# Seven opening products of 512 columns replaced by twenty-eight of 128 columns with half as many standing columns

## The chip, the cores and the metric

The kernel runs on one core of a Trainium2 chip. The metric is the device time of one execution in microseconds; lower is better. Before the change three runs took 174.32, 175.28 and 175.54 us, with a median of 175.28 us.

## What is computed

A gated cross-attention block, followed by a gated feed-forward block, over x of 4 x 1024 rows with 256 features (f32) and a context of 4 x 64 rows. Cut to what matters:

```
def attn(ix, ctx, W, b):
    ex, ec = ix @ W.T + b, ctx @ W.T + b
    a = softmax(einsum('bld,bmd->blm', ex, ec))
    return einsum('blm,bmd->bld', a, ctx)

def ffn(x, wg, wu, wd):               # integer weights times 1/127, hidden size 768
    h = silu(x @ wg.T) * (x @ wu.T)
    return h @ wd.T

x = x + tanh(g_xattn) * attn(layernorm(x), ctx, W, b)
x = x + tanh(g_ffn)   * ffn(layernorm(x), w_gate, w_up, w_down)
```

## The kernel before, in words

The 4096 rows are 32 tiles of 128 rows, taken in nine blocks of 2, 2, 4, 4, 4, 4, 4, 4 and 4 tiles (BLOCK_TILES). The order of work on every engine is written out by hand; engines meet through semaphores only. Each block passes through scores against the keys (`score`), softmax on VectorE and ScalarE, the product with the context (`attend`), a layer norm, and the feed-forward part: `gate_up` (gate and up products, L1023), SiLU on ScalarE, the product h on VectorE (L748), its split into two f16 halves on ScalarE and GpSimd (L380, L506), and `down` (L1037). While block k is in its feed-forward part, the attention of blocks k+2 and k+3 is slipped in between. These parts are full of TensorE products.

Ahead of the blocks stands a prologue, and the change is at its very start. The reference multiplies both x and the context by W; the kernel folds the two into one matrix, W with itself, called `gram`. So on TensorE's queue the order is:

1. `pe.wait_ge(warm_set, 1)`: VectorE has filled the constant tile `warm` (128 x 256 f32, read as 128 x 512 f16; L776).
2. `keep_warm(7, att_ps[1])` (L1068, its product at L1065): seven products of the constant tile with itself, 128 standing columns and 512 streamed ones, into a bank whose content nobody reads.
3. The wait for the load of W (`W_in`), then `gram_half` (L1045): five products over 257 or 258 columns or one column in f32. The trace has two pieces of each, ten in all, since an f32 product is done in two passes.
4. The bias product (L1079), one more `keep_warm` product, the first keys (L1087, L1059), the scores of the first two blocks (L929), and then further small products, with `keep_warm(2, ...)` and `keep_warm(3, ...)` between them at L1095 and L1098.

ScalarE copies `gram` out of its bank (L407) before the keys can be made, and later casts the weights to f16 (L399). All loads are issued by SyncE at the start without waiting for any engine; W comes first.

In the profile's rows "PE" is a product and "PEld" the load of its standing operand. Each product has its own load, also where the operand stays the same.

```
def keep_warm(n, bank):
    for _ in range(n):
        mm(bank[:], warm[:].bitcast(F16)[:, 0:P], warm[:].bitcast(F16), start=True, stop=True)

pe.wait_ge(warm_set, 1)
keep_warm(7, att_ps[1])
pe.wait_ge(W_in, 16)
gram_half(0, 0, hi=D + 1)
```

Of the kernel before, what the change touches and what calls it, by code (L numbers as in the profile page):

```python
# [7 lines left out]
F16 = mybir.dt.float16  # L8
# [6 lines left out]
P = 128  # L15
# [26 lines left out]
def gated_cross_attention_and_ffn(nc, x, x_T, ctx_T_in, ctx_m_in, W_laid, w_gate, w_up, w_down,  # L42
                                  w_gate_low, w_up_low, w_down_low, shape, out):
    B, S, D, M, HID = shape
# [10 lines left out]
    with ExitStack() as stack:  # L55
        def sb(name, shape, dt):
            return stack.enter_context(nc.sbuf_tensor(name, shape, dt))

        def psum(name):
            return stack.enter_context(nc.psum_tensor(name, [P, 512], F32))  # L60
# [87 lines left out]
        warm = sb("warm", [P, BLOCK // 2], F32)  # L148
# [10 lines left out]
        att_ps = [psum("att_ps0"), psum("att_ps1")]  # L159
# [759 lines left out]
        def _(pe):  # L919
            mm = nc.tensor.matmul  # L920
# [142 lines left out]
            def keep_warm(n, bank):  # L1063
                for _ in range(n):
                    mm(bank[:], warm[:].bitcast(F16)[:, 0:P], warm[:].bitcast(F16), start=True, stop=True)  # L1065

            pe.wait_ge(warm_set, 1)
            keep_warm(7, att_ps[1])  # L1068
            pe.wait_ge(W_in, 16)
            gram_half(0, 0, hi=D + 1)  # L1070
            pe.wait_ge(w_mean_set, 1)
# [126 lines left out]
            with pe.If(weights_are_wide(pe)):  # L1198
                pe.wait_ge(out_free, TILES)
                pe.wait_ge(wf_ready, 3)  # L1200
                with pe.Fori(0, TILES) as t:
# [12 lines left out]
                    for c in range(HC):  # L1214
                        last = mm(out_ps[0][:, 0:D], h32[:].rearrange("p c n -> p (c n)")[:, c * P:(c + 1) * P], wdF_T[:, c],
                                  start=(c == 0), stop=(c == HC - 1))
# [58 lines left out]
```

## Time and profile before

| | |
|---|---|
| median of 3 runs | 175.28 us |
| the three runs | 174.32, 175.28, 175.54 us |
| the profiled execution, whole | 174.86 us |
| its span, first to last instruction | 173.1 us |
| TensorE products busy | 163.8 us (95%) |
| VectorE, ScalarE, GpSimd busy | 119.1, 117.5, 94.5 us |
| mean granted TensorE clock | 0.996 |

Busy times are of the one profiled execution, and shares are of its span. A time in a row counts from the first instruction. The granted clock is a share of full speed, 2.4 GHz; TensorE has two levels, 2.4 and 1.2 GHz.

### The profile page before, as it was taken

Reading aid. Unit: us, or ns where it says so; the run is one execution under the profiler, and the core shown is the slowest. Engines: PE = TensorE matmul, PEld = TensorE weight load, DVE = VectorE, ACT = ScalarE, POOL = GpSimd, SP = SyncE. Lnnn points to the kernel's source line nnn. Section 1 sums busy time; section 2 is a strip of 40 time slices with the busy share of each in tenths; the row PEclk is TensorE's granted clock in tenths of the full one; section 3 lists DMA queues with packets and bytes.
Section 4 is the critical chain, followed back from the end, with each engine's and each line's share of the span. In section 5 each row is a group of like instructions: output and inputs, shape, how many; then the busy total and the mean of one; then the engine's idle time right before and its main releaser. Section 6 shows DMA issues by size and latency. Waiting matters only on the chain.

```text
span 173.1 us, 3231 instructions
## 1 busy us (share of the span) xinstructions
PE 163.8 (95%) x1071; PEld 107.7 (62%) x1071; DVE 119.1 (69%) x315; ACT 117.5 (68%) x252; POOL 94.5 (55%) x217
## 2 busy tenths in 40 slices
PE   7999897999999999999999999999999999999980
PEld 3868686777665484548564865476557545753660
DVE  2859979767976997589738983898499534853440
ACT  3454996985986776977697788678876178426510
POOL 2100538864369577556784767278546865606620
PEclk9999999999999999999999999999999999999998
DMA  5999999940020082106120523042404320620012
GB/s 173 348 310 300 408 409 408 423 158 0 0 71 24 0 123 82 69 4 121 31 120 4 110 43 127 0 82 46 146 4 79 73 90 4 121 121 0 0 31 94
DMA packets 21344, 20.59 MB, mean 119 GB/s; under 512 B 16080, under 2 KB 17360, under 8 KB 21328
## 3 DMA queue, kind: packets, MB, share of 16 engines
q1 hardware_dynamic: 21328, 20.39, 37.7%
q8 instruction: 9, 0.15, 0.4%
q14 instruction: 7, 0.06, 0.1%
HBM read 12.39 MB, written 4.19 MB: 96 GB/s over the span
## 4 chain that ended last, share of the span: by engine, by line
PE 67%; ACT 14%; DVE 9%; POOL 5%; issue 3%; DVEq 0%; POOLq 0%
PE gate_ps L1023 19%; PE up_ps L1023 18%; PE out_ps L1037 16%; DVE h L748 3%; PE att_ps L985 3%; ACT hhi L380 3%; POOL hlo L506 3%; ACT silu L374 2%; PE att_ps L1065 2%; PE out_ps L942 2%; ACT probs L327 2%; DVE y_sb L760 1%; DVE row_lo L735 1%; PE gate_ps L1045 1%; ACT row_hi L364 1%
## 5 line engine op out<-in xcount | busy, mean ns | idle before, releaser
L506 POOL TENSOR_TENSOR hlo<-h,hhi 128x512 f16<-128x512 f32 (+1 forms) x54 | 59.8, 1112 | 42.6 <-ACT hhi L380 42.5
L748 DVE SCALAR_TENSOR_TENSOR h<-up_ps,silu 128x512 f32<-128x512 f32 (+1 forms) x54 | 34.0, 629 | 31.3 <-ACT silu L374 31.0
L380 ACT CAST hhi<-h 128x512 f16<-128x512 f32 (+1 forms) x54 | 30.7, 568 | 22.6 <-DVE h L748 22.6
L1037 PE MATMUL out_ps<-wd_T,hhi 128*128 128x256 f16 x180 | 40.6, 273 | 1.3 <-POOL hlo L506 1.3
L1037 PE MATMUL out_ps<-wd_T,hlo 128*128 128x256 f16 x180 | 40.5, 273 | 0.0
L374 ACT ACTIVATE silu<-gate_ps 128x512 f32<-128x512 f32 (+1 forms) x54 | 29.4, 546 | 14.4 <-PE up_ps L1023 14.4
L1023 PE MATMUL gate_ps<-xhi,wg_T 128*128 128x512 f16 (+1 forms) x108 | 29.6, 356 | 1.1 <-ACT xhi L369 0.5
L1023 PE MATMUL up_ps<-xlo,wu_T 128*128 128x512 f16 (+1 forms) x108 | 29.6, 355 | 0.0
L1023 PE MATMUL gate_ps<-xlo,wg_T 128*128 128x512 f16 (+1 forms) x108 | 29.6, 355 | 0.0
L1023 PE MATMUL up_ps<-xhi,wu_T 128*128 128x512 f16 (+1 forms) x108 | 29.5, 355 | 0.0
L1037 PEld LDWEIGHTS out_ps<-wd_T,hhi 128*128 128x128 f16 x180 | 17.6, 98 | 6.2 <-POOL hlo L506 3.0
L1037 PEld LDWEIGHTS out_ps<-wd_T,hlo 128*128 128x128 f16 x180 | 17.6, 98 | 2.9
L1023 PEld LDWEIGHTS up_ps<-xlo,wu_T 128*128 128x128 f16 x108 | 10.6, 98 | 10.2
L1023 PEld LDWEIGHTS gate_ps<-xlo,wg_T 128*128 128x128 f16 x108 | 10.6, 98 | 10.2
L1023 PEld LDWEIGHTS up_ps<-xhi,wu_T 128*128 128x128 f16 x108 | 10.5, 97 | 10.2
L355 ACT ACTIVATE xn<-xs,shift,rsqrt 128x256 f32<-128x256 f32 x26 | 15.4, 596 | 0.6 <-POOL shift L553 0.6
L760 DVE SCALAR_TENSOR_TENSOR y_sb<-out_ps,out_coef,xs 128x256 f32<-128x256 f32 x30 | 12.4, 471 | 4.4 <-PE out_ps L1037 4.4
L1023 PEld LDWEIGHTS gate_ps<-xhi,wg_T 128*128 128x128 f16 x108 | 9.0, 98 | 10.3 <-issue 5.2
L327 ACT ACTIVATE probs<-scores,neg_max 128x64 f32<-128x64 f32 x32 | 10.8, 339 | 1.6 <-DVE neg_max L647 1.5
L704 DVE SCALAR_TENSOR_TENSOR xs<-att_ps,attn_coef,xs 128x256 f32<-128x256 f32 x28 | 11.6, 475 | 0.0
L720 DVE BATCH_NORM_STATS2 stats<-xs 128x6 f32<-128x256 f32 x32 | 11.4, 412 | 0.0
L593 DVE BATCH_NORM_STATS2 stats<-xs 128x6 f32<-128x256 f32 x32 | 11.4, 411 | 0.0
(151 smaller groups left out, 222.3 us busy)
## 6 DMA issues: line engine op xcount, KB each, us to landing
xs<-in_x SPq DMA_DIRECT2D x7, 512.0 KB, 11.1
xT<-in_x_T SPq DMA_DIRECT2D x7, 512.0 KB, 11.8
out_y<-y_sb SPq DMA_DIRECT2D x6, 512.0 KB, 2.6
wg_int<-in_w_gate SPq DMA_DIRECT2D x1, 768.0 KB, 17.4
wu_int<-in_w_up SPq DMA_DIRECT2D x1, 768.0 KB, 18.1
wd_int<-in_w_down SPq DMA_DIRECT2D x1, 768.0 KB, 18.9
xs<-in_x SPq DMA_DIRECT2D x2, 256.0 KB, 3.2
xT<-in_x_T SPq DMA_DIRECT2D x2, 256.0 KB, 4.4
```

The costliest lines, as they stand in the source:

```text
L327: last = nc.scalar.activation(probs[:, h, j], scores[:, h, j], ACT.Exp, bias=neg_max[:, h, j:j + 1], accum_out=prob_sum[:, h, j:j + 1])
L355: nc.scalar.activation(xn2[:, j], x_tile(FIRST[a] + j), ACT.Identity, bias=shift[:, 1, j:j + 1], scale=rsqrt[:, 1, j:j + 1]).then_inc(xn2_ ...
L374: nc.scalar.activation(silu[:, c % 2, 0:n], gate_ps[c % 2][:, 0:n], ACT.Silu, scale=1.0 / (LN_SCALE * QUANT)).then_inc(gate_free, 1)
L380: nc.scalar.copy(hhi[:, c, 0:n], h32[:, c, 0:n]).then_inc(hhi_ready, 1)
L506: nc.gpsimd.tensor_tensor(hlo[:, c, 0:n], h32[:, c, 0:n], hhi[:, c, 0:n], ALU.subtract).then_inc(hlo_ready, 1)
L593: v.bn_stats(stats[:, half, at + j], x_tile(FIRST[k] + j)).then_inc(bn1_done, 1)
L704: last = v.scalar_tensor_tensor(out=x_tile(FIRST[a] + j), in0=banks[j if a == 0 else pair][:, (0 if a == 0 else j % 2 * D):(D if a == 0 el ...
L720: last = v.bn_stats(stats[:, 1, j], x_tile(FIRST[a] + j))
L748: v.scalar_tensor_tensor(out=h32[:, c, 0:n], in0=up_ps[c % 2][:, 0:n], scalar=H_SCALE / (LN_SCALE * QUANT), in1=silu[:, c % 2, 0:n], op0=A ...
L760: v.scalar_tensor_tensor(out=y_sb[:, k % 2, j * D:(j + 1) * D], in0=y_bank(k, j)[:, y_cols(k, j)], scalar=out_coef[:, 0:1], in1=x_tile(FIR ...
L1023: last = mm(bank[:, 0:w].rearrange("p (j t) -> p j t", t=P), w_T[:, d, c * P:(c + 1) * P], half[:, k % 2, 0:BLOCK_TILES[k], d], start=(n = ...
L1037: last = mm(y_bank(k, j)[:, y_cols(k, j)], half[:, c, j * P:(j + 1) * P], wd_T[:, c], start=(c == 0 and n == 0 and first), stop=(c == HC - ...
```

## The change

The seven opening products become 28. Each of the seven is cut into four parts of 128 streamed columns, and each part has 64 standing columns (M = 64) in place of 128, so that it writes 64 partitions of the bank. The other calls of `keep_warm` stay as they are.

```diff
+            def keep_warm_narrow(n, bank, width):
+                for _ in range(n):
+                    for at in range(0, 512, width):
+                        mm(bank[0:M, at:at + width], warm[:].bitcast(F16)[:, 0:M], warm[:].bitcast(F16)[:, at:at + width], start=True, stop=True)
+
             pe.wait_ge(warm_set, 1)
-            keep_warm(7, att_ps[1])
+            keep_warm_narrow(7, att_ps[1], P)
             pe.wait_ge(W_in, 16)
```

TensorE's queue at the start of the program, before (-) and after (+); "warm" is the constant tile, a size is of the output, and lines below L1063 move by five:

```order
 L918 UNCONDITIONAL_BRANCH
-L1065 MATMUL att_ps<-warm 128x512 x7
+L1070 MATMUL att_ps<-warm 64x128 x28
 L1045 MATMUL gate_ps<-W_rows 128x257
 L1045 MATMUL gate_ps<-W_rows 128x258
 L1045 MATMUL gate_ps<-W_rows 128x1
 L1045 MATMUL gate_ps<-W_rows 128x258 x2
```

Only the opening is replaced; what follows stands in the same order, and so does everything on the other engines.

## Rows read from the trace of the kernel before

**Rows 1.** The page: engines, and slices of a fortieth of the span
```profile
PE 163.8 (95%) x1071; PEld 107.7 (62%) x1071; DVE 119.1 (69%) x315; ACT 117.5 (68%) x252; POOL 94.5 (55%) x217
...
PE   7999897999999999999999999999999999999980
...
PEclk9999999999999999999999999999999999999998
```

**Rows 2.** Chain that ended last, first 17.7 us: start us, length us, what
```profile
1.17 3.17 PE att_ps L1065 x7
4.34 2.06 PE gate_ps L1045 x10
7.03 0.48 ACT gram L407
7.56 0.66 PE up_ps L1087 x4
...
9.78 0.89 PE gate_ps L929 x8
...
16.25 1.46 ACT wg_T L399 x2
```

**Rows 3.** Timeline, TensorE products, 1.1 to 8.6 us
```profile
1.17 3.17 PE L1065 MATMUL att_ps<-warm 128*128 128x512 f16 x7 [1.17 <-DVE warm L776]
4.13 2.27 PE L1045 MATMUL gate_ps<-W_rows 128*128 128x257 f32 x10
```

**Rows 4.** Timeline, products of L1045, cut at 4.13, 4.4 and 5.9 us
```profile
4.13 0.52 PE L1045 MATMUL gate_ps<-W_rows 128*128 128x257 f32 x1
...
4.13 0.74 PE L1045 MATMUL gate_ps<-W_rows 128*128 128x257 f32 x2
...
5.59 0.82 PE L1045 MATMUL gate_ps<-W_rows 128*128 128x258 f32 x3
```

**Rows 5.** Line L1065, both stretches: duration ns min/median/max, first and last start
```profile
L1065 PE MATMUL att_ps<-warm x8: 376/634/634, 1.2 to 6.6; 128*128 128x512 f16 x8
L1065 PEld LDWEIGHTS up_ps<-warm x5: 98/98/153, 10.4 to 11.8; 128*128 128x128 f16 x5
L1065 PE MATMUL up_ps<-warm x5: 379/379/379, 10.5 to 12.0; 128*128 128x512 f16 x5
```

**Rows 6.** Timeline, TensorE products, 10.4 to 10.8 us
```profile
10.51 0.59 PE L1065 MATMUL up_ps<-warm 128*128 128x512 f16 x2
```

**Rows 7.** Lines L929 and L959, to 20 us: duration ns min/median/max
```profile
L929 PEld LDWEIGHTS gate_ps<-key_T,xT x8: 192/192/192, 9.6 to 10.3; 128*128 128x128 f32 x8
L929 PE MATMUL gate_ps<-key_T,xT x8: 275/275/275, 9.6 to 10.4; 128*128 128x64 f32 x8
...
L959 PEld LDWEIGHTS att_ps<-ident,probs x4: 108/108/113, 11.2 to 13.4; 128*64 128x64 f32 x4
```

**Rows 8.** Timeline, weight loads, 1.1 to 5 us
```profile
1.58 0.15 PEld L1065 LDWEIGHTS att_ps<-warm 128*128 128x128 f16 x1 [0.28 <-issue]
...
3.71 1.41 PEld L1045 LDWEIGHTS gate_ps<-W_rows 128*128 128x128 f32 x5 [0.28 <-DMA W_rows<-in_W]
```

**Rows 9.** Windows: busy us of each engine, granted clock, DMA share, GB/s
```profile
1.17:4.13 2.96, 2.96 (x7) 1.23 (x8) 0.47 (x3) 1.23 (x3) 0.81 (x3) 1.00 0.80 229
4.41:15.15 10.74, 10.52 (x67) 8.30 (x66) 7.63 (x35) 4.07 (x17) 0.79 (x3) 1.00 1.03 308
46.00:168.00 122.00, 121.29 (x764) 73.95 (x764) 84.03 (x186) 85.71 (x167) 75.72 (x155) 1.00 0.24 60
```

## The prediction, made before the run

> **What bounds the kernel now.** I read the page first. TensorE is busy for 163.8 of 173.1 us, and nearly every slice stands at nine tenths or more; the few below it are in the first quarter and at the very end [rows 1]. The stretch from 46 to 168 us is TensorE work almost without a gap (121.29 us of 122.00) [rows 9]. So whatever delays the opening is not made up later, unless another engine's fixed work absorbs it. The reader is to see that the edit touches only the first slice.
>
> Then the chain that ended last. It begins with the seven opening products (3.17 us from 1.17), goes on with the ten pieces of the products of W with itself (L1045, 2.06 us), then ScalarE's copy of the result, the key products, the scores, and ScalarE's weight casts at 16.25 us [rows 2]. The opening products are thus on the path. They are so only by position: the load of W_rows lands in time for the weight load of L1045 to start at 3.71 [rows 8], while the product of L1045 starts at 4.13, behind the seventh opening product [rows 3]. If the opening were shorter, at most 4.13 - 3.71 = 0.42 us could be won before W bounds instead.
>
> Third, the clock, since it is all that the opening products can be there for: their output is never read. The page prints a full clock in every slice, the first too [rows 1]. The durations say otherwise. An opening product takes 634 ns; the same instruction at 10.5 us takes 379 [rows 5]. Start to start it is (4.13 - 1.17) / 7 = 0.423 us in the opening [rows 3] and 0.59 - 0.38 = 0.21 us at 10.5 us [rows 6]. That is a factor of two, the lower and the higher of the two levels, 1.2 and 2.4 GHz. I take the durations, and read the 1.00 of the first slices as the absence of a record. The rise lies inside L1045. Its first piece (257 columns) takes 0.52 us, its second ends at 4.13 + 0.74 = 4.87, and late in the group three pieces take 0.82 us with 0.38 for the last, so 0.22 us each [rows 4]. From 1.17 to 4.13 the engine had been busy for 2.96 us of 2.96 [rows 9], on products that fill all 128 standing columns.
>
> **The change part by part.**
>
> *Streaming of the opening.* Seven times 512 columns go, 28 times 128 come: the same 3584 columns. At the step of the half clock 128 columns take 0.423 / 4 = 0.106 us, so 28 x 0.106 = 2.96 us, against 7 x 0.423 = 2.96. Difference 0.
>
> *Twenty-one more weight loads.* Each product has a load of its own, before (1071 of each [rows 1]) and after. In the opening each load begins with the product before it (1.58, [rows 8]) and lies beside it. In question is whether a load fits beside only 0.106 us of product. The trace has no 64-column load in f16. The nearest rows are the scores (L929): eight products of 64 columns in f32 go by in 0.89 us, 0.111 each [rows 2], with a load of 192 ns and a product of 275 ns [rows 7]. So a load's duration is mostly latency, loads and products overlap, and the pace there is that of loading 128 f32 columns. A 64-column f32 load takes 108 ns [rows 7]. My estimate from these: at full clock 64 columns pace at half of 0.111, 0.056 us; at half clock 0.111 for f32, and less for f16. The upper value gives 28 x 0.111 = 3.11, +0.15 us; f16 gives 0. I take 0, since the new products are f16 as the old ones are. The far bound from above is a load in no way beside its product: the 0.15 us of the opening's f16 load [rows 8] on each, 28 x 0.15 = +4.2 us. From below it is the 0.42 us that W leaves.
>
> By the Trainium skill ("TensorE: Matmul & The Clock Gate", section "Weight-path perf modes — Fast Weight Load (FWL) and DoubleRow") the fast load is only used when all 128 columns stand and the type is not FP32, so the narrow load loses it; that rule speaks against the change. The page's section on LDWEIGHTS gives columns / 1.2 in ns, an estimate of 53 ns for 64, still below the product's step, and then the sum stays as it is. No row here shows a narrow f16 load.
>
> *Sequencing.* The 42 added instructions are issued on TensorE's queue alone. The scores show a load and a product each 0.111 us [rows 2], close to the 0.106 wanted; at 0.111 it is again +0.15. I take 0.
>
> *What is queued behind.* The wait on W and L1045. Nothing else is moved: other engines' order is the same, and none waits for the opening's output. The bank att_ps1 is next used by products of the same queue. There is no added wait.
>
> *The clock.* This has no row of before: no stretch there goes from half to full clock on half-filled columns. If what counts is that products run, the new opening is as busy as the old one and the rise stays where it was: 0. If it counts how much of the array works, it doesn't (below). I take 0, because the stretch of the scores, with 64 columns streamed per 0.111 us, that is 0.056 us of streaming in each 0.111, holds the full clock; partial use of the engine does not by itself lose it. That shows how it holds and not how it rises, and so the other answer keeps a good share.
>
> By the Trainium skill (the same page, section "What's actually happening") the default is the lower level, and being busy, not a number of matmuls, releases it. By that rule 28 back-to-back products are worth seven long ones and nothing is added; the factor of two in the rows agrees. The page says nothing of standing columns, so it doesn't settle the rival.
>
> *Sum.* 0 + 0 + 0 + 0 on the profiled execution's 174.86 us (173.1 of span and 1.8 around it). That run lies 0.42 under the median of 175.28, and the three runs spread over 1.22 us. The change applied to the median gives 175.3.
>
> **The rivals.**
>
> *A. The clock rises later, because 64 standing columns work half the array* (slower). Place: L1045 and the products behind it. In the trace the clock rose inside L1045, just after the opening; here the full-width L1045 would be the first work that counts in full. Then all of L1045 runs at half clock. At full clock the group is 9 steps of about 0.22 and the two one-column pieces, together 2.06 us less the 0.14 us by which its first steps were slow (the second piece started at 4.87 - 0.38 = 4.49, so the first step was 0.36 against 0.22): 1.96 us [rows 2 to 4]. Doubled it is 3.9 us, +1.8 us over now: 177.1. A little more half clock goes over the key products (0.66 us) [rows 2]; a little less if the rise falls inside the group. So +1.0 to +2.4, 176.3 to 177.7. It decides from the point at which the rise comes after 4.9 us rather than at 4.4. For it: all busy products before the rise were full. Against it: the holding at partial use.
>
> *B. As A, but f32 products and short ones do not raise the clock either*, and it stays low until the first f16 gate products, which come behind the weight casts of 16.25 us [rows 2]. From 4.41 to 15.15 us TensorE is busy for 10.52 us [rows 9], nearly all of it on the chain; doubled it is up to +10.5: about 185. For it: nothing but that no rise is seen on such work. Against it: in the trace the full clock was held throughout it.
>
> *C. The loads don't lie beside.* 28 times the 0.056 us of my estimate for a narrow load: +1.5, 176.8, with the far end +4.2. For it: the steps would be the shortest at half clock anywhere. Against it: L929's pace.
>
> *D. The opening gets shorter* (the change doesn't do what it says, the clock rises during the narrow products, or they run at less than 0.106). W bounds it: -0.42, 174.9.
>
> **How the numbers follow.** Forecast (no effect beyond 0.6 us either way): 0.60. A: 0.24. B: 0.05. C: 0.08. D: 0.03. One per cent is 1.75 us, about what a measurement of this kernel can tell from no change. Half of A lies above it (0.12), all of B (0.05), a third of C (0.03): slower 0.20. D cannot reach -1%, and I leave 0.02 for faster; the same 0.78. The range: the forecast's low side is the fastest run's level, 174.4; the high side takes in A nearly to its end, 177.4, and leaves out B and the far end of C.
>
> **What would show it.** Right: 28 products 0.106 us apart from 1.17, L1045's first product at 4.1 to 4.2, its last pieces 0.22 us apart, and the rest shifted by under 0.3 us. A: the same opening, but L1045's ten pieces over some 3.9 us with durations near 0.52 and more, and the second half of the key products at about 9.4 instead of 7.56. B: scores 0.22 apart instead of 0.111. C: the opening's steps above 0.12 us and L1045 starting after 4.6. D: L1045 starting before 4.0. The forecast is wrong if the span moves by more than 1 us while the opening is unchanged, or if anything behind 46 us changes its own pace.

## The result, and the profile after

The changed kernel took 173.75 us (median of 13 runs, 173.13 to 174.42), against 175.08 us (13 runs, 174.32 to 176.16) for the kernel before, taken beside it. The ratio is 0.9912, with a 95% interval of 0.9892 to 0.9933: 0.9% faster (the two medians alone differ by 1.33 us, 0.8%). The forecast was 175.3 us, no effect, with a range from 174.4 to 177.4; the time lies below it. The profiled execution took 173.44 us, 1.42 less than the profiled one of before (174.86 us); its span is 171.6 us, against 173.1.

The page of the changed kernel:

```profile
span 171.6 us, 3273 instructions
...
PE 164.0 (96%) x1092; PEld 109.4 (64%) x1092; DVE 119.0 (69%) x315; ACT 117.5 (68%) x252; POOL 94.5 (55%) x217
...
PEclk9999999999999999999999999999999999999999
...
q8 instruction: 9, 0.15, 0.4%
```

TensorE has 21 more products, and its busy time is nearly the same, 164.0 us against 163.8 [rows 1]. The opening, from the timeline of TensorE's products, with the durations by form (min/median/max in ns) below it:

```profile
1.17 3.20 PE L1070 MATMUL att_ps<-warm 128*64 128x128 f16 x28 [1.17 <-DVE warm L776]
...
4.30 2.32 PE L1045 MATMUL gate_ps<-W_rows 128*128 128x257 f32 x10
```

```profile
L1070 PEld LDWEIGHTS att_ps<-warm x28: 128/177/177, 1.2 to 3.9; 128*64 128x64 f16 x28
L1070 PE MATMUL att_ps<-warm x28: 314/314/316, 1.2 to 4.1; 128*64 128x128 f16 x28
```

As worked out ahead, 28 products take the place of seven in the same time: 3.20 us against 3.17 [rows 3], so each step is (3.20 - 0.31) / 27 = 0.107 us. The narrow load takes 177 ns and is hidden beside the products all the same; L1045 starts at 4.30 instead of 4.13 and takes 2.32 us. (The later start goes with the 64 standing columns and not with the cutting: it is 4.29 us in e2 below, which has the narrow products alone, and 4.13 in e1, which has the cut ones alone.) The chain that ended last shows the same small delay passed on:

```profile
1.17 3.20 PE att_ps L1070 x28
4.37 2.25 PE gate_ps L1045 x10
16.46 1.46 ACT wg_T L399 x2
```

The weight casts start at 16.46 us, 0.21 later than before [rows 2]. And so it stays, through 46 to 168 us:

```profile
46.00:168.00 122.00, 121.20 (x765) 73.89 (x764) 84.04 (x187) 85.92 (x167) 75.89 (x155) 1.00 0.24 60
```

121.20 us of TensorE work, against 121.29 [rows 9]. The chain ends with the four additions into y_sb (L760), first before and then after:

```profile
166.97 1.71 DVE y_sb L760 x4
```

```profile
167.16 1.72 DVE y_sb L760 x4
```

They start 0.19 us *later* in the changed kernel. Up to here nothing was won, and the whole gain is made in the last six microseconds, at the issue of the stores, which the prediction never looked at. A row of SPq is the time that SyncE takes to issue a transfer. These are the last four stores (L277) of before, all four together and then the third and the fourth by themselves:

```profile
167.48 3.40 SPq L277 DMA_DIRECT2D out_y<-y_sb  x4
...
168.33 2.07 SPq L277 DMA_DIRECT2D out_y<-y_sb  x1
...
170.45 0.43 SPq L277 DMA_DIRECT2D out_y<-y_sb  x1
```

and of after, all four and the third:

```profile
167.67 1.79 SPq L277 DMA_DIRECT2D out_y<-y_sb  x4
...
168.52 0.45 SPq L277 DMA_DIRECT2D out_y<-y_sb  x1
```

Before, the four issues take 3.40 us; after, 1.79. The third takes 2.07 us in the one and 0.45 in the other. That is 1.61 us less at the end and 0.19 more at the start of it, 1.42 together: the difference of the two profiled executions. By windows (busy time of TensorE, loads, VectorE, ScalarE, GpSimd, granted clock, DMA share, GB/s) the stall of before is a hole in the transfers; first before, then after:

```profile
168.40:169.40 1.00, 0.00 (x0) 0.00 (x0) 0.28 (x1) 0.00 (x0) 0.00 (x0) 1.00 0.76 242
169.40:170.40 1.00, 0.00 (x0) 0.00 (x0) 0.00 (x0) 0.00 (x0) 0.00 (x0) 1.00 0.03 4
170.40:171.40 1.00, 0.00 (x0) 0.00 (x0) 0.00 (x0) 0.00 (x0) 0.00 (x0) 1.00 0.44 146
```

```profile
168.60:169.60 1.00, 0.00 (x0) 0.00 (x0) 0.27 (x1) 0.00 (x0) 0.00 (x0) 1.00 0.80 267
169.60:170.60 1.00, 0.00 (x0) 0.00 (x0) 0.00 (x0) 0.00 (x0) 0.00 (x0) 1.00 0.68 231
170.60:171.60 1.00, 0.00 (x0) 0.00 (x0) 0.00 (x0) 0.00 (x0) 0.00 (x0) 1.00 0.00 0
```

For one microsecond in the middle of the stores the DMA engines move 4 GB/s; in the changed kernel they go on at 231. What else runs there is one instruction load: the DMA queue q8 brings pieces of the engines' programs, each of 16 KB in one packet. (q1 carries the data.) The row of q8 for 168.4 to 168.6 us of before:

```profile
q8 instruction: 1, 0.02, 48.4%
```

and for 164.7 to 164.9 us of after, where the last load of q8 now lies, ahead of the stores:

```profile
q8 instruction: 1, 0.02, 41.2%
```

The last figure is the packet's whole time as a share of 16 DMA engines over the window. Of 16 x 0.2 us it makes 1.55 us in the one and 1.32 us in the other; the traces' own records start the packets at 168.48 and 164.77 us.

### The profile page after: what moved, and what is told of

It is laid out like the page before. It is cut to its first block, busy times and chain, and to the rows that moved or that the text cites. A ratio compares the mean times of both kernels' runs of the same rounds, so it can differ in the third digit from the quotient of the medians.

```text
span 171.6 us, 3273 instructions
## 1 busy us (share of the span) xinstructions
PE 164.0 (96%) x1092; PEld 109.4 (64%) x1092; DVE 119.0 (69%) x315; ACT 117.5 (68%) x252; POOL 94.5 (55%) x217
## 4 chain that ended last, share of the span: by engine, by line
PE 68%; ACT 14%; DVE 9%; POOL 5%; issue 3%; DVEq 0%; POOLq 0%
PE gate_ps L1023 19%; PE up_ps L1023 18%; PE out_ps L1037 16%; DVE h L748 3%; PE att_ps L985 3%; ACT hhi L380 3%; POOL hlo L506 3%; ACT silu L374 2%; PE att_ps L1070 2%; PE out_ps L942 2%; ACT probs L327 2%; DVE y_sb L760 1%; DVE row_lo L735 1%; PE gate_ps L1045 1%; ACT row_hi L364 1%
## 5 line engine op out<-in xcount | busy, mean ns | idle before, releaser
L760 DVE SCALAR_TENSOR_TENSOR y_sb<-out_ps,out_coef,xs 128x256 f32<-128x256 f32 x30 | 12.4, 472 | 4.4 <-PE out_ps L1037 4.4
L327 ACT ACTIVATE probs<-scores,neg_max 128x64 f32<-128x64 f32 x32 | 10.8, 340 | 1.6 <-DVE neg_max L647 1.5
```

The source lines that it names most:

```text
L327: last = nc.scalar.activation(probs[:, h, j], scores[:, h, j], ACT.Exp, bias=neg_max[:, h, j:j + 1], accum_out=prob_sum[:, h, j:j + 1])
L760: v.scalar_tensor_tensor(out=y_sb[:, k % 2, j * D:(j + 1) * D], in0=y_bank(k, j)[:, y_cols(k, j)], scalar=out_coef[:, 0:1], in1=x_tile(FIR ...
```

## The experiments

All are edits of the kernel before, except the last. The theory from these two traces: TensorE's program comes in pieces of 16 KB, each is loaded by one packet of q8, and the 42 added instructions (21 products, each with its load) move the last load away from the last four stores. The rival: something in the opening itself, above all its 64 standing columns.

**Count against width.** Two kernels separate the change's two halves: one cuts the products but keeps 128 standing columns, the other keeps seven products and halves the columns.

```diff
-            keep_warm(7, att_ps[1])
+            keep_warm_cut(7, att_ps[1], P, P)      # 28 products, 128 standing columns
```

> The opening as 28 products of 128 columns, but with all 128 standing columns. Theory (instruction load): the 42 added TensorE instructions move the last 16 KB instruction load of queue q8 ahead of the four last stores, so the stores' issues on SyncE take 1.8 us together and not 3.4, and the time is 1.2 to 1.5 us under the kernel before (ratio about 0.992), as with the change. Rival (half array): the gain comes from 64 standing columns in the opening; then this kernel takes the time of before, ratio 0.998 to 1.002, and the stores still take 3.4 us.

Measured: 174.09 against 175.47 us, ratio 0.991 (0.9881 to 0.994). Its rows:

```profile
4.13 3.18 PE L1045 MATMUL gate_ps<-W_rows 128*128 128x257 f32 x10
...
168.39 1.79 SPq L277 DMA_DIRECT2D out_y<-y_sb  x4
```

```diff
-            keep_warm(7, att_ps[1])
+            keep_warm_cut(7, att_ps[1], 512, M)    # 7 products, 64 standing columns
```

> The opening as seven products of 512 columns as before, with 64 standing columns: as many instructions as before, half the array. Theory (instruction load): time of before, ratio 0.998 to 1.002, the last 16 KB load of q8 again near 168.5 us and one of the four last store issues near 2 us. Rival (half array): 1.2 to 1.5 us faster. Rival A of the prediction (late rise of the clock): L1045 over 3.9 us, 1.8 us slower.

Measured: 175.23 against 175.47 us, ratio 0.9992 (0.9961 to 1.0023).

```profile
4.29 2.58 PE L1045 MATMUL gate_ps<-W_rows 128*128 128x257 f32 x10
...
167.94 3.28 SPq L277 DMA_DIRECT2D out_y<-y_sb  x4
```

The first has the change's gain and the stores in 1.79 us; the second has neither. Of the change's two halves it is the added instructions that matter. The rows also speak to the clock. With half the columns L1045 takes 2.58 us (2.32 in the changed kernel); with all of them it took 2.27 before and 3.18 in e1. No later rise goes with half the array in these profiles: rival A needed 3.9.

**The same number of instructions elsewhere.** The opening stays, and 21 gate and up products in the fifth block (k = 4) are done in two parts:

```diff
-  last = mm(bank[:, 0:w]..., w_T[...], half[:, k % 2, 0:BLOCK_TILES[k], d], ...)
+  for part in range(parts):          # two parts for the first 21 products from k = 4 on
+      last = mm(bank[:, part * q * P:(part + 1) * q * P]..., w_T[...], half[:, k % 2, part * q:(part + 1) * q, d], ...)
```

> The opening as before; instead 21 gate and up products of 512 columns in the fifth block are done as two of 256, which adds the same 42 TensorE instructions near 85 us. Theory (instruction load): the last load moves ahead of the stores, 1.0 to 1.5 us faster than before (the splits may cost 21 x 3 ns). Rival (something in the opening): time of before, plus 0 to 0.1 us.

Measured: 173.95 against 175.47 us, ratio 0.9917 (0.989 to 0.9945).

```profile
167.86 1.80 SPq L277 DMA_DIRECT2D out_y<-y_sb  x4
```

The gain comes without touching the opening. The rival is gone.

**A third of the count.**

```diff
-            keep_warm(7, att_ps[1])
+            keep_warm_cut(7, att_ps[1], 256, P)    # 14 products
```

> The opening as 14 products of 256 columns, 128 standing: 14 more instructions than before, a third of the change's. Theory (instruction load): the last load moves only about 14 / 12.6 per us = 1.1 us ahead, to about 167.4 us, and ends at 168.4 to 168.9, still at the start of the first stores: between none and all of the gain, 0 to 1.4 us faster, with store issues between 1.8 and 3.4 us. Rival (something in the opening): time of before.

Measured: 175.59 against 175.47 us, ratio 0.9977 (0.9931 to 1.0022).

```profile
4.13 3.35 PE L1045 MATMUL gate_ps<-W_rows 128*128 128x257 f32 x10
...
168.43 3.47 SPq L277 DMA_DIRECT2D out_y<-y_sb  x4
```

Its median stays slow. In the profiled execution the stores take 3.47 us, and the load of q8 starts between 169.4 and 169.6 us, 1.0 us after the first store's issue (168.43). In the kernel before it was the same 1.0 us (168.4 to 168.6 and 167.48). I had expected it 1.1 us earlier, in proportion to 14 instructions. So the load does not slide with the count; something near the end sets it off. Both loads start 0.60 us after TensorE's last product does (167.88 us before, 168.84 here). What stands there on TensorE is the branch of L1198, which jumps over the path for wide weights. That led to a second form, the jump form: the load comes because the branch lands in the next piece of the program. The first is the crossing form: the load comes when TensorE's instructions, as they run, pass the end of a piece. The four kernels below were made to tell the forms apart.

Not all of e4 is slow, though: two of its ten executions took 173.31 and 173.75 us, less than any of the kernel before (the lowest anywhere is 174.08) and as little as the fast kernels. By their times they had no stall at the end; there is no trace of them.

**Larger counts, and the jump.** Three kernels have the split as above, with 64, 100 and 128 products split (128, 200 and 256 instructions more). The fourth leaves what runs alone and shortens the jump; it leaves out TensorE's work for wide weights, which it could no longer serve:

```diff
             with pe.If(weights_are_wide(pe)):
                 pe.wait_ge(out_free, TILES)
-                pe.wait_ge(wf_ready, 3)
-                with pe.Fori(0, TILES) as t:
...
```

> The opening as before; 64 gate and up products from the fifth block on are split in two: 128 TensorE instructions more than before. Both forms of the theory expect a fast end here. Crossing form (the load comes when TensorE's program runs over the end of a 256-instruction piece): the last load some 7 us ahead of the stores. Jump form (before, the load comes because the branch at the end jumps over the unused path of some 124 instructions into the next piece): likewise. Store issues 1.8 us together, 1.0 to 1.4 us faster than before, less about 0.2 for the splits. If the fast end needed just 42 instructions: time of before.

> 100 splits, 200 TensorE instructions more than before. Crossing form: the last load some 11 us ahead of the stores, fast, 0.9 to 1.3 us under before. Jump form: the unused path now straddles the next end of a piece (it does so for additions of about 150 to 260), so a load starts about 1.0 us after the first store's issue, the third store's issue takes near 2 us, time of before plus 0.1 to 0.4 us.

> 128 splits, 256 TensorE instructions more than before: a whole piece of 16 KB, so the same place within a piece as before. Both forms: slow end as before (load 1.0 us after the first store's issue, third issue near 2 us), time of before plus 0.2 to 0.6 us for the splits, one more load of q8 (ten). If more instructions as such made the kernel faster: 1.3 us or more under before.

> The kernel before, with the unused path for wide weights left out on TensorE (it is never taken with these weights): the same instructions run, but the branch at the end jumps over almost nothing. Jump form: no load behind the branch, store issues 1.8 us together, 1.2 to 1.5 us faster than before. Crossing form: nothing that runs has changed, the load stays 1.0 us after the first store's issue, time of before.

| kernel | TensorE instructions more | us | before, same chip | ratio (95% interval) | four store issues, us |
|---|---|---|---|---|---|
| e4 | 14 | 175.59 | 175.47 | 0.9977 (0.9931 to 1.0022) | 3.47 |
| e1 | 42 | 174.09 | 175.47 | 0.991 (0.9881 to 0.994) | 1.79 |
| e3 | 42 | 173.95 | 175.47 | 0.9917 (0.989 to 0.9945) | 1.80 |
| e5 | 128 | 173.83 | 175.59 | 0.9882 (0.9856 to 0.9908) | 1.80 |
| e6 | 200 | 175.78 | 175.59 | 1.0007 (0.9981 to 1.0032) | 3.03 |
| e7 | 256 | 175.48 | 175.59 | 0.9986 (0.9962 to 1.0011) | 2.89 |
| e8 | 0, short jump | 174.28 | 175.59 | 0.9922 (0.9899 to 0.9945) | 1.80 |

The times of e5 and e8 are medians of four runs, the others of ten; the store issues are those of the one profiled execution.

The rows behind the last four, q8's row of the page and the stores. 64 split:

```profile
168.06 1.80 SPq L277 DMA_DIRECT2D out_y<-y_sb  x4
```

100 split:

```profile
q8 instruction: 10, 0.16, 0.4%
...
167.80 3.03 SPq L277 DMA_DIRECT2D out_y<-y_sb  x4
```

128 split, with its L1045 group:

```profile
q8 instruction: 10, 0.16, 0.4%
...
4.13 3.11 PE L1051 MATMUL gate_ps<-W_rows 128*128 128x257 f32 x10
...
168.57 2.89 SPq L277 DMA_DIRECT2D out_y<-y_sb  x4
```

Short jump:

```profile
q8 instruction: 8, 0.13, 0.3%
...
167.61 1.80 SPq L277 DMA_DIRECT2D out_y<-y_sb  x4
```

The crossing form fails twice. It wanted 200 more instructions to be fast, and they are slow; it wanted no effect of the unused path, and leaving it out gives 0.8%. The jump form was made after e1 to e4, so the lower four rows are its test, and they come out as it said: fast at 128 and with the short jump, slow at 200 and 256. With the upper rows it is fast at 42 and slow at 0 and, in eight of ten executions, at 14; why e4 is at times fast it doesn't say. Not all that was expected came: e7 was to take 0.2 to 0.6 us more than before for its splits and takes none more, e5 gains 1.76 us between the medians where at most 1.4 was expected, and its last load starts 5.4 us ahead of the stores (162.68 and 168.06) and not some 7. The time of a load doesn't follow the count evenly, and no run says why. The number of q8 loads goes with it, and also says whose loads they are: nine before and after, ten with 200 or 256 more instructions on TensorE, eight where its unused path is gone and the branch needs no further piece.

**The stall and the queue.** In the kernel before, two of the four last stores go to ScalarE's queue:

```diff
-            for j in range(BLOCK_TILES[LAST]):
+            for j in range(0, BLOCK_TILES[LAST], 2):
                 store_y(LAST, j, j + 1)
...
+            for j in range(1, BLOCK_TILES[LAST], 2):
+                act.wait_ge(out_free, FIRST[LAST] + j + 1)
+                act.dma_start(out[...][:, j * D:(j + 1) * D], y_sb[:, LAST % 2, j * D:(j + 1) * D]).then_inc(y_free[LAST % 2], 16)
```

> The kernel before, but the second and the fourth of the four last stores are issued by ScalarE, the first and the third by SyncE. The instruction load still comes behind the branch, 1.0 us after the first store's issue. If it holds up whatever store is issued while it runs, on either queue: the fourth issue, on ScalarE near 168.7 us, takes 1.5 to 2 us, and the time is 0 to 0.5 us under before. If the stall belongs to SyncE's queue alone, which by then has issued both of its stores: no issue over 0.6 us, and 1.3 to 1.8 us under before.

Measured: 175.16 against 175.19 us, ratio 0.9986 (0.9949 to 1.0022). The two stores on ScalarE, ns min/median/max:

```profile
L483 ACTq DMA_DIRECT2D out_y<-y_sb x2: 383/1165/1947, 168.3 to 169.1; - x2
```

The one issued while the load runs takes 1.95 us, on the other queue. The stall does not belong to SyncE; it meets whichever store is issued then.

The records of the six profiles with a stall show what the stalled issue waits for (times in us):

| kernel | load starts | after the first store's issue | load lasts | stalled issue takes | its end after the load's end |
|---|---|---|---|---|---|
| before | 168.48 | 1.00 | 1.55 | 2.07 | 0.37 |
| e2 | 168.94 | 1.00 | 1.43 | 1.95 | 0.37 |
| e4 | 169.44 | 1.01 | 1.62 | 2.15 | 0.37 |
| e6 | 168.87 | 1.07 | 1.10 | 1.71 | 0.39 |
| e7 | 169.61 | 1.04 | 1.10 | 1.57 | 0.28 |
| e9 | 168.89 | 1.03 | 1.78 | 1.95 | 0.38 |

In all six the load starts 0.60 to 0.66 us after TensorE's last product does, and the stalled issue ends 0.28 to 0.39 us after the load, however long that is. The packets of q1 say more. These are its rows of before for 168 to 169.4 us and for 169.4 to 170.4, and of after for all four stores:

```profile
q1 hardware_dynamic: 270, 0.25, 51.6%
...
q1 hardware_dynamic: 4, 0.00, 3.1%
```

```profile
q1 hardware_dynamic: 576, 0.52, 44.5%
```

A store has 576 / 4 = 144 packets, so the first two have 288. Fifteen sixteenths of that is 270, what 15 of the 16 DMA engines would carry. The other 18 packets wait: the first goes at 170.02, when the load ends (170.03), and when the fourth has gone, at 170.35, the third store's issue ends (170.40). The counts, 270 and 274, are the same in all six profiles (in e9 for SyncE's own two stores).

The last kernel is the changed one with the same edit:

> The changed kernel with the same two stores moved to ScalarE: a version meant to beat both. The load is out of the way at 164.8 us, and the fourth issue no longer waits for the third's 0.45 us: 0.2 to 0.5 us under the changed kernel, 1.5 to 2.0 under before (ratio 0.989 to 0.991).

Measured: 173.91 against 175.19 us, ratio 0.9897 (0.9848 to 0.9945).

```profile
L483 ACTq DMA_DIRECT2D out_y<-y_sb x2: 339/360/382, 168.6 to 169.4; - x2
```

The median is of four runs. It is faster than the kernel before; 0.2 to 0.5 us under the change was expected and isn't seen. Against the change (0.9912) the intervals overlap, and whether the second queue adds anything isn't settled.

## Why the prediction was wrong

*The terms of the opening were right*, but for a start of L1045 0.1 us later than the 4.1 to 4.2 that was given. Streaming, 0 expected: 3.20 us against 3.17. The narrow load was put beside its product, 0: the step is 0.107 us, and rival C (1.5 us) is out. By the Trainium skill ("TensorE: Matmul & The Clock Gate", "Weight-path perf modes — Fast Weight Load (FWL) and DoubleRow") the narrow load loses the fast path; whether it did can't be told from the total, since at 177 ns of latency it was hidden all the same. The clock, 0: no later rise, rival A out by e2 and the changed kernel, rival B with it. D didn't occur: L1045 started 0.17 later and not sooner.

*The step that failed* is the one called "What is queued behind": "Nothing else is moved". In the order of instructions nothing is, but 42 instructions more on TensorE move everything behind them within the pieces in which its program is loaded, and with that the place of the branch at the end. The prediction counted the added instructions as issue time alone, at 0 to 0.15 us; in place of that term the runs show 1.33 us less between the medians, and in the profiled executions a store issue that no longer stalls (2.07 us before, 0.45 after). So it had the path wrong too: it gave a gain no other way than a shorter opening (rival D, at most 0.42 us), and its own sign of being wrong, the span moving by more than 1 us while the opening is unchanged, is what came. It should have asked what the last loads of q8 coincide with. The page of before had the row (nine loads, 0.15 MB, so 16 KB each), and its timeline has a store issue of 2.07 us among eleven of at most 0.57. I had followed the chain of waits, which ends with the last addition and shows neither. The prediction also read the clock row of the page as full in every slice; the last stands at 8. That is no cause: the clock is granted at 0.50 from 171.7 us on, after TensorE's last product (168.16 us).

*Why the change helps.* Before, the branch at L1198 lands in a piece that has not been loaded ahead. The load starts 1.0 us after the first store's issue, and the third store's issue stands for 2.07 us. With 42 instructions more the load comes at 164.8 us, 2.9 us before the stores begin, when q1 moves nothing, and none comes behind the branch. The reading that fits both is that TensorE's program then runs over the end of the piece ahead of the branch, which finds its target's piece loaded; the trace shows the load's time and not which instruction asked for it. By this reading the end of the piece lies 14 to 42 instructions behind the branch of the kernel before (e4 slow in the main, e1 and e3 fast). By the Trainium skill ("Runtime: NRT & Kernel Launch", section "Instruction fetch mechanics") a program comes in blocks of 16 KiB, 256 instructions, and a taken branch out of the current window forces a fetch. These runs agree, with 256 instructions bringing the slow end back (e7) and the short jump removing it (e8). The page calls the cost of running over the end of a block mostly hidden, and that of a branch a stall of the engine that branches; here TensorE has no product left by then, and the 1.4 us are paid by the stores.

*What stays open.* The transfers drop to 4 GB/s during the stall, so it isn't bandwidth. The 18 packets held back, one DMA engine's share of two stores, and the issue that ends once four of them have gone fit a store that must wait for room on the one DMA engine that carries the load. But no record names the engine of a packet, and why the issue needs just that much room, and so falls to the third store and not the second, isn't shown. Open too are e4's two fast executions and, only bounded and not counted, the exact place of the branch within its piece.

## What to carry to other kernels

An edit that adds or removes instructions on an engine moves its program loads, and at the end of the kernel a load can cost the last stores more than the edit itself is about. So where a time changes and the chain of waits doesn't, compare the last microseconds of SyncE's issues and the instruction queue's rows first. A branch over a long unused path is worth a look of its own: where it lands in the program decides whether a load starts beside the last stores, and here leaving the path out of one engine's program, or shifting it by 42 instructions, was worth 0.8 to 0.9%. A shift can as well bring the load back, as 200 and 256 instructions did.

## What had not been expected of the hardware

The time of one store issue, 0.33 to 0.45 us alone, is 1.57 to 2.15 us beside a 16 KB instruction load that takes 1.10 to 1.78 us, on either issuing engine, and ends 0.28 to 0.39 us after the load. One sixteenth of the packets of the two stores before it waits until the load ends.

The moment of the clock's rise varies from run to run as much as between any forms of the opening. With the very opening of before, the ten pieces of L1045 took 2.27 us before, 2.43 in e8, 2.47 in e6, 2.70 in e5, 2.75 in e3, 2.80 in e9 and 3.11 in e7; with the cut one 3.18 in e1 and 3.35 in e4, and with half the standing columns 2.32, 2.58 and, in e10, 2.82. Each is one profiled execution. A single profile can thus differ by nearly 1 us at its head from chance, and e1's, whose head was 0.9 us later than the kernel before's, still belongs to a kernel that is 0.9% faster.
